# The mix with the values of a graph-attention kernel: one block of four key chunks at the seventh tile of the next pair, in place of two blocks of two chunks

## The chip, the cores and the metric

The kernel runs on one core of one Trainium2 chip. The metric is the device time of one execution in microseconds (us), and the figure of a kernel is the median of its runs.

## The reference

Sixteen images of 512 nodes with 256 features go through one attention layer with eight heads of 32 channels. Cut to what matters:

```
h = maximum(layernorm(x), 0)
q, k, v = h @ Wq + bq, h @ Wk + bk, h @ Wv + bv        # split into 8 heads of 32
scores = q k^T / sqrt(32) + (1 - adj) * -1e9           # adj: 512 x 512, shared by all images
attn = softmax(scores)
out = x + (attn v) @ Wo + bo
```

All of it is float32. The part that the change touches is `attn v`, the mix of the probabilities with the values.

## The kernel before, in words

**Work and tiles.** An image is a slot of the program. Its attention is cut into 32 tiles: eight heads (two groups g of four) times four blocks of 128 queries. A tile is 128 queries of one head against all 512 keys, a 128x512 piece. Tile u of the slot is called tile u; eight consecutive tiles (four heads, two query blocks) are a pair of head tiles, or pair for short, so a slot has pairs 0 to 3.

**One tile's way through the engines.** PE (TensorE) makes the scores in one matmul (L649) into one of three PSUM banks. DVE adds the mask, negates and takes the row extreme in one pass (`mask_tile`, L453). ACT takes the exponential and sums the rows (`exponentials`, L333). PE transposes the 128x512 probabilities in four 128x128 transposes (`turn`, L665) into one of two PSUM buffers, and ACT copies them to SBUF (`take_turned`, L343), except at tiles 3 and 5 of a pair, where DVE does (L464). Once all eight tiles of a pair are turned and copied, PE mixes them with the values: for each of the four key chunks k it issues one matmul of each of the four heads, 32 output rows each, side by side (`mix`, L682). A matmul of float32 operands appears as two records, so a chunk is eight records and a block of two chunks is sixteen.

**What sets the order.** Every engine runs its instructions in the order in which they are written; there is no planner. The order is a table by tile number: `slot` of PE (L792 to L815) does, at tile u, the scores of tile u+3, then the mix chunks that are due, then the turn of tile u, then any piece of the neighbouring images. ACT at tile u does the exponential of tile u+2 and the copy of tile u (L368 to L387); DVE at tile u does the mask of tile u+3 and then its other work (L519 to L559). `MIX_AT` (L55) says at which tile of a pair each of the chunks 0 to 3 of the pair before is mixed. The pieces: at tile 1 the reciprocals of the image before (L691), at 3 and 4 the transposes of the next image's h (L698), at 7 to 12 and 21 to 26 its projections to q and k (L705), at 14 to 19 the output projection of the image before (L716), at 20 reciprocals again, at 27 to 31 the next image's v (L716), two pieces of them at tile 28. Tiles 0, 2, 5, 6 and 13 have no piece.

**Waits around the mix.** The first chunk waits for the copies of the pair's last tile, for v, and, for pairs 0 and 2, for `divided`, the DVE multiplication (L503) that empties `ps_mixed`. That division stands at DVE's tiles 24 and 8 (`DIVIDE_AT`, L67) and waits for the mix of pairs 1 and 3. A copy of a turned tile waits for the mix of the pair two before it (`mixed`). `turn` of tile u waits for the exponential of tile u and the copy of tile u-2 (L660 to L663). The scores of tile u+3 wait for the mask of tile u (L637).

**Ends of the slots.** At its tile 31, DVE masks the tile 34 (tile 2 of the next slot), inverts the row sums (L488), spreads them (L494), and adds the bias to v (L483); at tile 0 it masks tile 3 of the next slot. Slots 1 to 14 are seven rounds of a hardware loop of two slots each (L176 to L182), so that six slot ends have a jump back. In the last slot the last pair is mixed in one piece after tile 31, four chunks in a row (L838, L839), into another PSUM place.

The lines that the prediction's steps touch:

```
MIX_AT = (4, 4, 7, 7)
...
for k in range(R):
    if u % PAIR == MIX_AT[k]:
        if u >= PAIR:
            mix(b, par, u // PAIR - 1, k, first)
        elif not first:
            mix(b - 1, 1 - par, PAIRS - 1, k, False)
turn(b, u, first)
```

Of the kernel before, what the change touches and what calls it, by code (L numbers as in the profile page):

```python
# [51 lines left out]


RECIP_1, TURN_H, Q_0, K_0, OUT_0, OUT_1, RECIP_0, Q_1, K_1, V_0, V_1 = 0, (1, 2), 3, 4, 5, 6, 7, 8, 9, 10, 11
MIX_AT = (4, 4, 7, 7)  # L55
RECIP_AT = (20, 1)
TURN_H_AT = (3, 4)
Q_AT = ((7, 8, 9), (21, 22, 23))
# [12 lines left out]
def graph_attention(nc, x, adj, wq, bq, wk, bk, wv, bv, wo, bo, out):  # L71
# [13 lines left out]
    with ExitStack() as ctx:  # L85
# [532 lines left out]
        def _(pe):  # L618
# [173 lines left out]
            def slot(b, par, first, last):  # L792
                for u in range(TILES):
# [3 lines left out]
# [3 lines that stand above are left out]
# [77 lines left out]
```

## Time and profile before

| | |
|---|---|
| Runs | 756.19 us median (755.98, 756.19, 757.7) |
| Profiled execution | span 757.6 us; the run of 757.7 us is the one beside it |
| PE, PE weight load | 728.6 us (96%), 560.1 us (74%) |
| ACT, DVE, POOL | 641.3 us (85%), 608.9 us (80%), 178.3 us (24%) |
| Chain that ended last | PE 88%, issue 5%, ACT 4%, DVE 1%, DMA 1% |
| Mix in `ps_mixed` (L682) | 2016 records, 134.9 us of PE, 16% of the chain |
| Mean granted TensorE clock | 0.986 |

A row of the lines view is a group of like instructions: its busy time in all, the mean of one in ns, and the idle time of its engine just before them with what ended it. A row of the timeline is: start in us, length in us, engine, line, what is written and read, how many instructions were merged, and in brackets the idle time before with its releaser. Matmuls overlap, so the distance from start to start tells what one costs, not its length. PEld is the weight load of PE.

### The profile page before, as it was taken

To read this page: it belongs to the slowest core of one execution; us is meant where nothing else is said; L and a number is where in the kernel's file an instruction comes from. 1 tells how busy PE (TensorE), PEld (TensorE's weight loads), DVE (VectorE), ACT (ScalarE), POOL (GpSimd) and SP (SyncE) were. 2 spreads that over 40 slices of the span, in tenths; PEclk is the share of its full clock that TensorE was granted. 3 is DMA by queue.
4 is the path that set the end of the run, shared out by engine and by line. 5 is a ranking of instruction groups with operands and counts; after the bars stand their busy time and mean duration, and the time that the engine had idled before them with its cause. 6 is when DMAs were issued, how large, how long until landed. Compare 5 with 4: busy or idle time off the path is not lost.

```text
span 757.6 us, 21087 instructions
## 1 busy us (share of the span) xinstructions
PE 728.6 (96%) x6080; PEld 560.1 (74%) x6080; DVE 608.9 (80%) x1650; ACT 641.3 (85%) x1539; POOL 178.3 (24%) x147
## 2 busy tenths in 40 slices
PE   7899999989999899998999999998999989999997
PEld 7667777767777677776777777776777777777775
DVE  5888878878788788877889778886888868797875
ACT  2698989879898798987899788997988979888995
POOL 1213222132411223221232311324122232121300
PEclk9999999999999999999999999999999999999999
DMA  6764466544466454566445565454565444655520
GB/s 208 173 150 117 99 161 141 138 109 109 126 141 161 106 122 109 128 163 143 106 113 129 132 142 139 107 130 114 131 145 133 116 111 117 168 112 118 133 59 29
DMA packets 48283, 96.36 MB, mean 127 GB/s; under 512 B 9872, under 2 KB 11152, under 8 KB 48016
## 3 DMA queue, kind: packets, MB, share of 16 engines
q1 hardware_dynamic: 47168, 93.36, 50.9%
q8 instruction: 67, 1.10, 0.7%
q10 hardware_dynamic: 976, 1.31, 0.6%
q14 instruction: 72, 0.59, 0.2%
HBM read 19.14 MB, written 8.39 MB: 36 GB/s over the span
## 4 chain that ended last, share of the span: by engine, by line
PE 88%; issue 5%; ACT 4%; DVE 1%; DMA 1%; POOL 0%; DVEq 0%; ACTq 0%; POOLq 0%
PE ps_turned L665 30%; PE ps_mixed L682 16%; PE ps_scores L649 15%; PE ps_misc L705 12%; PE ps_misc L716 11%; ACT probs L333 2%; PE ps_misc L698 2%; PE ps_misc L691 2%; ACT probsT L343 1%; DMA x_in<-in_x_dram 1%; DVE masked L453 0%; PE ps_scores L821 0%; PE ps_scores L644 0%; PE ps_scores L682 0%; PE ps_misc L849 0%
## 5 line engine op out<-in xcount | busy, mean ns | idle before, releaser
L453 DVE CUSTOM_DVE_ANT_0 masked<-ps_scores,mask 128x512 f32<-128x512 f32 x512 | 347.1, 685 | 129.2 <-PE ps_scores L649 85.2
L333 ACT ACTIVATE probs<-masked,negmax 128x512 f32<-128x512 f32 x512 | 371.6, 727 | 43.6 <-DVE negmax L453 26.0
L665 PE MATMUL ps_turned<-ident,probs 128*128 128x128 f32 x2048 | 319.4, 279 | 6.6 <-ACT probsT L343 5.8
L665 PEld LDWEIGHTS ps_turned<-ident,probs 128*128 128x128 f32 x2048 | 246.0, 142 | 103.1 <-issue 53.4
L343 ACT COPY probsT<-ps_turned 128x512 f32<-128x512 f32 x384 | 223.0, 581 | 48.6 <-PE ps_turned L665 46.4
L649 PE MATMUL ps_scores<-stack 128*128 128x512 f32 x508 | 218.2, 429 | 13.8 <-issue 12.9
L682 PE MATMUL ps_mixed<-probsT,v 128*32 128x256 f32 x2016 | 134.9, 385 | 0.0
L294 POOL TENSOR_TENSOR attnT<-attn_full,attnT 128x512 fp32r<-128x512 f32 x31 | 40.1, 1294 | 319.5 <-DVE attnT L511 319.5
L649 PEld LDWEIGHTS ps_scores<-stack 128*128 128x128 f32 x508 | 97.2, 191 | 23.6 <-issue 14.8
L333 ACT ACTIVATION_READ_ACCUMULATOR probs<-masked,negmax 128x1 f32 x512 | 99.7, 195 | 0.0
L286 POOL TENSOR_TENSOR split<-full,split 128x512 fp32r<-128x512 f32 x60 | 78.4, 1317 | 69.7 <-DVE split L479 69.7
L682 PEld LDWEIGHTS ps_mixed<-probsT,v 128*32 128x32 f32 x2016 | 52.6, 109 | 56.4 <-issue 32.6
L464 DVE COPY probsT<-ps_turned 128x512 f32<-128x512 f32 x128 | 87.8, 686 | 1.0 <-PE ps_turned L665 1.0
L705 PE MATMUL ps_misc<-hT,w_q 128*128 128x512 f32 x192 | 67.2, 434 | 1.5 <-ACT full L358 0.8
L705 PE MATMUL ps_misc<-hT,w_k 128*128 128x512 f32 x192 | 67.1, 434 | 0.0
L716 PE MATMUL ps_misc<-w_o,attnT 128*128 128x256 f32 x360 | 64.6, 301 | 0.0
L716 PE MATMUL ps_misc<-w_v,hT 128*128 128x256 f32 x384 | 64.1, 297 | 0.0
L716 PEld LDWEIGHTS ps_misc<-w_v,hT 128*128 128x128 f32 x384 | 50.3, 189 | 0.4 <-ACT full L358 0.4
L716 PEld LDWEIGHTS ps_misc<-w_o,attnT 128*128 128x128 f32 x360 | 48.4, 189 | 0.0
L280 POOL TENSOR_TENSOR residual<-residual,bias_o 128x1024 f32<-128x1024 f32 x16 | 38.4, 2400 | 35.7 <-DMA residual<-in_x_dram 35.7
L453 DVE DVE_READ_ACCUMULATOR2_ANT negmax<- 128x1 f32 x512 | 42.4, 83 | 0.0
L274 POOL TENSOR_SCALAR variance<-meanvar 128x4 f32<-128x4 f32 x16 | 3.7, 230 | 136.1 <-DVE meanvar L429 136.1
(57 smaller groups left out, 498.5 us busy)
## 6 DMA issues: line engine op xcount, KB each, us to landing
stack<-split SPq DMA_DIRECT2D x512, 128.0 KB, 2.4
x_in<-in_x_dram SPq DMA_DIRECT2D x16, 512.0 KB, 3.3
residual<-in_x_dram SPq DMA_DIRECT2D x16, 512.0 KB, 3.3
out_dram<-residual SPq DMA_DIRECT2D x32, 256.0 KB, 2.9
probsT<-in_adj_dram ACTq DMA_DIRECT2D x1, 1024.0 KB, 9.4
probsT<-in_L_gnn_Wq_dram SPq DMA_DIRECT2D x1, 256.0 KB, 4.6
probsT<-in_L_gnn_Wk_dram SPq DMA_DIRECT2D x1, 256.0 KB, 7.0
probsT<-in_L_gnn_Wv_dram SPq DMA_DIRECT2D x1, 256.0 KB, 4.9
```

What stands on the lines that cost most here:

```text
L280: pool.tensor_tensor(residual[:, par], residual[:, par], bias_o[:].unsqueeze(1).to_broadcast([P, R, D]), ALU.add).then_inc(residual_made, 1)
L286: pool.tensor_tensor(split[:, c, 2 * i + 1], full[:, i], split[:, c, 2 * i].bitcast(F32), ALU.subtract).then_inc(split_made, 1)
L294: pool.tensor_tensor(attnT[:, 1, g], attn_full[:, g], attnT[:, 0, g].bitcast(F32), ALU.subtract).then_inc(attn_lo_made, 1)
L333: act.activation(probs[:, w % RING], masked[:, w % RING], ACT.Exp, scale=-1.0, bias=negmax[:, w:w + 1], accum_out=sums[:, par, w:w + 1]).t ...
L343: act.copy(probsT[:, grain % 4, j], ps_turned[:, u % 2]).then_inc(turned_out_act, 1)
L453: dve.tensor_tensor_reduce(out=masked[:, w % RING], in0=ps_scores[:, w % SCORE_BANKS], in1=mask[:, r], scale=-1.0, scalar=HUGE, op0=ALU.ad ...
L464: dve.tensor_copy(probsT[:, grain % 4, j], ps_turned[:, u % 2]).then_inc(turned_out_dve, 1)
L649: pe.matmul(ps_scores[:, w % SCORE_BANKS], stack[:, par, GROUP * g + j, 0, r * P:r * P + P], stack[:, par, GROUP * g + j, 1], start=True, ...
L665: last = pe.transpose(ps_turned[:, u % 2, k], probs[:, u % RING, k * P:k * P + P], ident[:])
L682: last = pe.matmul(place[HD * j:HD * j + HD], v[:, par, k, head * HD:head * HD + HD], probsT[:, 2 * half:2 * half + 2, j, k], start=(k == ...
L705: last = pe.matmul(bank(place), w[:, w_part, c, half * P:half * P + P], hT[:, h_part, c], start=(part == 0 and c == 0), stop=(part == 2 an ...
L716: last = pe.matmul(bank(place)[:, i * D:i * D + D], left[:, left_part, c, r * P:r * P + P], w[:, w_part, c], start=(part == 0 and c == 0), ...
```

## The change

The table that places the four chunks gets one value for all of them. Each chunk still issues the same four matmuls. At tiles 4, 7, 12, 15, 20, 23, 28 and 31 of a slot PE now mixes nothing, and at tiles 6, 14, 22 and 30 it mixes four chunks in a row, between the scores of tile u+3 and the turn of tile u.

```diff
--- before.py
+++ after.py
@@ -52,7 +52,7 @@
 RECIP_1, TURN_H, Q_0, K_0, OUT_0, OUT_1, RECIP_0, Q_1, K_1, V_0, V_1 = 0, (1, 2), 3, 4, 5, 6, 7, 8, 9, 10, 11
-MIX_AT = (4, 4, 7, 7)
+MIX_AT = (6, 6, 6, 6)
 RECIP_AT = (20, 1)
 TURN_H_AT = (3, 4)
```

## Rows read from the trace of the kernel before

**Rows 1.** The page, busy time of the engines (part 1).
```profile
PE 728.6 (96%) x6080; PEld 560.1 (74%) x6080; DVE 608.9 (80%) x1650; ACT 641.3 (85%) x1539; POOL 178.3 (24%) x147
```
**Rows 2.** The waits of all engines, those of PE and its weight load.
```profile
PEld ps_turned L665 <- issue: 53.4, 136, 0.5
...
PEld ps_mixed L682 <- issue: 32.6, 118, 0.4
...
PE ps_scores L649 <- issue: 12.9, 6, 2.3
...
PE ps_turned L665 <- ACT probsT L343: 5.8, 15, 0.7
```
**Rows 3.** Timeline of PE at tiles 15 and 16 of one slot.
```profile
317.53 0.40 PE L649 MATMUL ps_scores<-stack 128*128 128x512 f32 x1
317.86 1.07 PE L682 MATMUL ps_mixed<-probsT,v 128*32 128x256 f32 x16
318.86 0.66 PE L665 MATMUL ps_turned<-ident,probs 128*128 128x128 f32 x4
319.27 0.72 PE L716 MATMUL ps_misc<-w_o,attnT 128*128 128x256 f32 x4
319.83 0.39 PE L649 MATMUL ps_scores<-stack 128*128 128x512 f32 x1
...
320.97 0.39 PE L649 MATMUL ps_scores<-stack 128*128 128x512 f32 x1
```
**Rows 4.** Timeline of PE at the end, a block of two chunks and one of four.
```profile
746.99 1.07 PE L682 MATMUL ps_mixed<-probsT,v 128*32 128x256 f32 x16
747.99 0.66 PE L665 MATMUL ps_turned<-ident,probs 128*128 128x128 f32 x4
...
749.37 1.93 PE L682 MATMUL ps_scores<-probsT,v 128*32 128x256 f32 x32 [0.28 <-issue]
751.23 0.97 PE L849 MATMUL ps_misc<-w_o,attnT 128*128 128x256 f32 x6
```
**Rows 5.** Timeline of ACT behind tile 15: copy, exponential.
```profile
319.56 0.59 ACT L343 COPY probsT<-ps_turned 128x512 f32<-128x512 f32 x1 [0.35 <-PE ps_turned L665]
320.04 0.72 ACT L333 ACTIVATE probs<-masked,negmax 128x512 f32<-128x512 f32 x1
```
**Rows 6.** Timeline of PE across a slot end: scores 34, turns 3 and 7.
```profile
296.33 0.39 PE L649 MATMUL ps_scores<-stack 128*128 128x512 f32 x1
...
301.88 0.66 PE L665 MATMUL ps_turned<-ident,probs 128*128 128x128 f32 x4 [0.42 <-ACT probsT L343]
...
307.89 0.66 PE L665 MATMUL ps_turned<-ident,probs 128*128 128x128 f32 x4
```
**Rows 7.** Timeline of DVE and ACT across that slot end.
```profile
297.64 0.25 DVE L488 RECIPROCAL recip<-sums 128x16 f32<-128x16 f32 x1
297.92 1.37 DVE L494 COPY recip_wide<-recip 128x512 f32<-128x512 f32 x1
299.22 0.68 DVE L483 TENSOR_TENSOR v<-ps_misc,bias_v 128x512 f32<-128x512 f32 x1
299.82 0.68 DVE L453 CUSTOM_DVE_ANT_0 masked<-ps_scores,mask 128x512 f32<-128x512 f32 x1
300.54 0.72 ACT L333 ACTIVATE probs<-masked,negmax 128x512 f32<-128x512 f32 x1 [0.42 <-DVE negmax L453]
301.26 0.57 ACT L343 COPY probsT<-ps_turned 128x512 f32<-128x512 f32 x1
```
**Rows 8.** Timeline of PE and DVE, scores and the mask of them with DVE idle.
```profile
286.70 0.39 PE L649 MATMUL ps_scores<-stack 128*128 128x512 f32 x1
...
287.27 0.69 DVE L453 CUSTOM_DVE_ANT_0 masked<-ps_scores,mask 128x512 f32<-128x512 f32 x1 [1.59 <-PE ps_scores L649]
```
**Rows 9.** Busy time and granted clock, first tiles after two jumps back (us, PE, PEld, DVE, ACT, POOL, PEclk, DMA, GB/s).
```profile
162.40:168.13 5.73, 5.36 (x45) 3.89 (x45) 4.48 (x14) 5.07 (x13) 0.00 (x0) 1.00 0.76 166
345.19:351.81 6.62, 6.62 (x45) 5.29 (x45) 5.08 (x14) 5.63 (x13) 0.00 (x0) 0.74 0.79 175
```

## The prediction

> **What bounds the kernel now.** The page comes first: PE is busy for 96% of the span, ACT for 85%, DVE for 80% [rows 1]. Busy alone would not settle it, since matmul records overlap, so I read the waits next. PE itself waited for ACT's copies 15 times, 5.8 us in all, and six times for its own instruction stream, 12.9 us, at the six jumps back [rows 2]. Nothing else of size holds PE, so it is the bound nearly everywhere, and a change in PE's own work counts in full wherever the others keep up. The same view has a second message: the weight loads of the turns sat idle 53.4 us and those of the mix 32.6 us with nothing to wait for but issue, in 136 and 118 places, about as many as there are mix blocks (63 pairs times two is 126) [rows 2]. So something is paid at the borders of a block. "Nothing to tell from no change" is 0.3% below, 2.3 us.
>
> **Part 1, the borders of a block.** What two chunks cost in the stream is read from start to start. Tile 15 has a block and a piece: scores to scores is 319.83 - 317.53 = 2.30 us. Tile 16 and 17 have a piece and no block: 320.97 - 319.83 = 1.14 us. A block of two chunks costs 1.16 us [rows 3]. What four chunks in a row cost is in the same trace, in the last slot: the 16-record block takes 1.00 us from its start to the start of what follows, the 32-record block 751.23 - 749.37 = 1.86 us [rows 4]. The second two chunks add 0.86 us, not 1.16, so 0.30 us of each block is its two borders. The change merges two blocks of each of 63 pairs (the 64th, the last, was already one block and stays): 63 x 0.30 = 18.9 us at most. The bounds of this term are 0 (the price goes with the chunks after all) and 0.30 a pair; I take 0.30, since the four-chunk row is the same code on the same shapes, and only the PSUM place differs.
>
> The Trainium skill has two rules that pull apart here. "TensorEngine Tiling (Array Packing)", Key Properties, says that changing the tiling mode drains the engine; the mix uses four column tiles and everything around it the whole array, so by that rule two of four changes of mode per pair go, and the sum falls as above. The same page, Instruction Overhead, puts a fixed cost on every matmul; by that alone the 16 matmuls of a pair cost the same in one block or in two, and the sum is zero. The rows on the two lengths of block agree with the first.
>
> **Part 2, who starves behind a block of 1.86 us.** The turn of tile u stands behind the block, ACT's copy behind the turn, and the next exponentials behind the copy. ACT's round of one tile is exponential 0.72 (301.26 - 300.54) plus copy 0.48 (320.04 - 319.56), so 1.20 us; 0.72 at the two tiles that DVE copies [rows 5, 7]. PE's round is 1.14 with a piece. Over the seven tiles between two blocks, PE with pieces needs about 8 us and ACT about 5 x 1.20 + 2 x 0.72 + 1 of other copies = 8.4. ACT falls behind by half a microsecond and then gets a block of 1.86 us in which to catch up. When the block starts, ACT still owes at most two rounds and an exponential, 3.1 us less what passed since the last turn, 0.7, so 2.4 us; the copy behind the block can start 1.86 + 0.70 = 2.56 us after it starts [rows 3, 4, 5]. ACT goes idle for a moment and comes out with everything done; the next turn that needs its new copy is two tiles later, 2.3 us, and the copy is done 1.2 us after the turn. So at tiles 14 and 22, with pieces before and behind, I charge no wait. DVE there has 0.6 us of mask per tile and its small extras; the mask of tile u+4 comes later by the longer block, but the exponential that needs it stands two rounds away. 16 slots x 2 pairs x 0.30 = -9.6 us.
>
> No DMA is issued from PE, ACT or DVE inside the slots, and nothing is moved past SP's or POOL's instructions. The division at DVE's tiles 24 and 8 gets its mix one tile earlier, the next pair's first chunk needs it two tiles later than now, and the copies of the next pair but one wait for a mix that lies one tile earlier. None of these waits can get worse.
>
> **Part 3, the slot ends.** Here the pairs mixed at 28 and 31 (now 30) and at 4 and 7 of the next slot (now 6) meet. Between tile 30 and tile 6, five tiles have short or no pieces, and DVE has its heaviest round. Take the scores of tile 34 as zero; they are at 296.33 [rows 6]. Before, the two chunks at tile 31 stood behind these scores, and DVE did its round meanwhile; turn 3 then came at 301.88, 5.55 us later, and it waited: for ACT's copy at 301.26, behind the exponential at 300.54, behind the mask at 299.82 [rows 6, 7]. Afterwards four chunks stand in front of these scores. A block of four costs 1.16 + 0.86 = 2.02 us there and tile 28 no longer has its 1.16: +0.86 us ahead of zero. Behind zero, the chain on DVE starts from the scores: 0.57 until the mask starts (287.27 - 286.70, where DVE was idle as it will be here) [rows 8], mask 0.60, reciprocal 0.28, spreading 1.30 (299.22 - 297.92), v 0.60, mask 0.60, hand-over 0.12, exponential 0.72, copy 0.57: 5.4 us until turn 3, where PE alone would be there at 5.55 - 1.16 - 0.42 = 4.0 [rows 6, 7]. So the block that left tile 31 gives back only 5.55 - 5.4 = 0.15 us, not 1.16. From turn 3 to turn 7 took 6.01 us [rows 6] and loses its 0.30 in full, as ACT has just time enough with no block at tile 4. Together +0.86 - 0.15 - 0.30 = +0.41 us at each such slot end, where the merging alone would give -0.60. The bounds are -0.60 (DVE's spreading is short, it ran 1.37 us here) and +0.86 (nothing comes back); I take +0.41, from the rows. There are nine slot ends without a jump: 9 x 0.41 = +3.7 us.
>
> At the six with a jump back, PE stands still about 2.1 us for its instructions (12.9 / 6) [rows 2]; DVE's chain ends in that time, and both merges count in full: 6 x 0.60 = -3.6 us. The last slot's last merge falls where PE waits for ACT anyway: 0.
>
> **Part 4, the clock.** After five of the six jumps the granted clock fell to its lower level, 1.2 GHz, as in the second row: the first tiles took 6.62 us at 0.74 where the jump without a fall shows 5.73 us at 1.00 [rows 9]. One fall costs 0.9 us. What PE did before it is the pause at the jump, and that stays. Whether a shorter loop meets it as often, no row tells: between none left (-4.5 us) and a sixth (+0.9 us) I take no change.
>
> **Sum.** -9.6 + 3.7 - 3.6 = -9.5 us against the profiled execution's 757.7 us, of which the span is all but 0.1: 748.2 us. The median of the runs shown lies 1.5 us below that execution, so 746.7 us.
>
> **Rival 1, the full saving.** The waits at the slot ends are absorbed, because POOL runs beside DVE's spreading copy at another time and it shrinks. Then 63 x 0.30 counts: 756.2 - 18.9 = 737.3 us. For it: PE waited in only 15 places. Against it: the chain through the mask is there in the rows. Chance 0.12.
>
> **Rival 2, no saving at the borders.** The 0.30 us is an artefact of where the four-chunk block stood, behind a pause and in another PSUM place. Then only the slot ends count, where Part 3 without its 0.60 gives +1.0 us: 756.2 + 9 x 1.0 = 765 us at worst, and 756 us if the waits are also smaller. Against it: 118 idle stretches of the weight load right in front of the blocks [rows 2]. This is also what the Trainium skill's fixed cost per matmul would bring. Chance 0.08, half of it within 0.3%.
>
> **Rival 3, slower: ACT starves behind every block.** After a block the turns run at PE's pace and ACT's copy cannot follow, so PE waits at the second turn behind each block, as it did at turn 3 for 0.42 us [rows 6]. It decides from 0.30 us a pair on; the end is the whole extra length of the block, 0.86 us. At 0.5 us a pair: 756.2 + 63 x (0.5 - 0.3) = 768.8 us. For it: ACT's round of 1.20 us is longer than PE's 1.14, and PSUM holds only two turned tiles. Against it: the two tiles of eight that DVE copies, and ACT's 15% of idle time. Chance 0.12.
>
> **How the numbers follow.** The forecast has 0.68: its own range is 741 (slot ends at no cost to one half, fewer falls of the clock) to 754 (slot ends at +0.86, 4 us more, a wait or two elsewhere). Rival 1 0.12, rival 2 0.08, rival 3 0.12. The range of 8 in 10 runs from 738 to 757: it takes in all of the forecast and most of rival 1's side, and leaves out rival 3. Faster by over 0.3% is the forecast but for 0.03, and rival 1: 0.77. Within 0.3%: 0.03, half of rival 2 and a light form of rival 3: 0.09. Slower: the rest, 0.14.
>
> **What would show it.** In the profile of the changed kernel: 32-record blocks of 1.93 us with 1.86 us to the next turn; a tile with block and piece at 3.16 us from scores to scores (2.30 + 0.86); issue waits of the turns' weight loads near 27 us instead of 53.4, since half the blocks are gone; PE's busy time about 15 us lower; waits of the turns for ACT above 5.8 us, at tile 3 of the slots without a jump, with turn 3 5.4 us behind scores 34; no waits of PE at tiles 15 to 17 and 23 to 25. I am wrong if the 32-record block takes near 2.14 us (rival 2), or if turns behind tiles 14 and 22 wait for ACT (rival 3).

## The result and the profile after

The changed kernel takes 760.06 us in the median of 10 runs (756.72 to 764.69), the kernel before 757.04 us in 10 runs, the three shown above among them. The ratio is 1.0051 with a 95% interval of 1.0028 to 1.0075: half a per cent slower, where I had forecast 746.7 us and at most 757.0.

The page of the changed kernel, its span and the busy time of the engines (part 1, as [rows 1]):

```profile
span 759.0 us, 21087 instructions
PE 715.8 (94%) x6080; PEld 565.4 (74%) x6080; DVE 608.8 (80%) x1650; ACT 631.8 (83%) x1539; POOL 178.0 (23%) x147
```

PE is busy 12.8 us less than in [rows 1], and the span is 1.4 us longer. So the work on PE shrank as forecast, and some 14 us of new idle time came in. The timeline of PE at tile 14 and behind it shows the block itself:

```profile
316.58 0.48 PE L649 MATMUL ps_scores<-stack 128*128 128x512 f32 x1
316.99 1.93 PE L682 MATMUL ps_mixed<-probsT,v 128*32 128x256 f32 x32
318.85 0.66 PE L665 MATMUL ps_turned<-ident,probs 128*128 128x128 f32 x4
319.27 0.71 PE L716 MATMUL ps_misc<-w_o,attnT 128*128 128x256 f32 x4
319.81 0.40 PE L649 MATMUL ps_scores<-stack 128*128 128x512 f32 x1
```

From the block to the turn it is 318.85 - 316.99 = 1.86 us, the figure of the last block of [rows 4]. The waits view has what is new, beside [rows 2]:

```profile
PEld ps_turned L665 <- issue: 29.0, 82, 0.4
PEld ps_mixed L682 <- issue: 17.1, 63, 0.4
PE ps_turned L665 <- ACT probsT L343: 13.5, 28, 1.6
PE ps_scores L649 <- issue: 11.5, 5, 2.9
PEld ps_misc L705 <- DVE residual L516: 9.7, 14, 0.9
PE ps_misc L705 <- DVE residual L516: 6.4, 13, 0.6
```

The idle time at the borders has halved. Two waits have grown or come: the turns wait for ACT 28 times instead of 15, and the projection at L705 waits for DVE's addition of the output projection (L516) in 14 slots, for which the waits of the kernel before have no row. The forecast has no term for that second wait.

To see where the time went I read PE's timeline from scores to scores over each quarter of a slot. "Tiles 8 to 15" is from the scores issued at tile 8 to those issued at tile 16. The sums are over slots 1 to 14, the single values are those of the slots without a disturbance (where even and odd slots differ, both):

```
                 tiles 0-7           8-15                16-23                 24-31
                 one slot   sum      one slot   sum      one slot       sum    one slot   sum
before           9.85       146.4    10.98      153.7    11.36          159.0  11.91      180.7
after            10.18      148.9    10.68      149.6    11.73, 11.96   165.4  11.65      175.4
```

Sums of the outer quarters hold the six jumps back and the falls of the clock; their single values don't. Tiles 8 to 15 lost the forecast 0.30 us per slot (-4.1 us in all). Tiles 24 to 31 and 0 to 7 together lost 2.8 us. Tiles 16 to 23 gained 6.4 us where -4.2 was forecast. The rest, +1.9 us, lies in the first and the last slot (34.09 us to 34.99 over tiles 8 to 31 of the first, 28.49 to 29.61 over tiles 0 to 23 of the last), -0.7 us at the start and +0.5 us at the tail: -4.1 - 2.8 + 6.4 + 0.9 + 1.1 - 0.7 + 0.5 = +1.3 us, the difference of the two spans but for rounding.

What holds PE at tile 21 stands in the timeline of the changed kernel, PE and DVE together (rows of other work left out):

```profile
325.52 0.39 PE L649 MATMUL ps_scores<-stack 128*128 128x512 f32 x1
...
326.17 0.42 DVE L420 BATCH_NORM_STATS2 bn<-x_in 128x6 f32<-128x256 f32 x1
326.50 0.67 DVE L453 CUSTOM_DVE_ANT_0 masked<-ps_scores,mask 128x512 f32<-128x512 f32 x1
...
327.10 0.69 DVE L516 TENSOR_TENSOR residual<-ps_misc,residual 128x512 f32<-128x512 f32 x1
...
327.84 0.74 PE L705 MATMUL ps_misc<-hT,w_q 128*128 128x512 f32 x2 [0.38 <-DVE residual L516]
```

and in the kernel before, the same place:

```profile
324.39 0.39 PE L649 MATMUL ps_scores<-stack 128*128 128x512 f32 x1
324.71 1.07 PE L682 MATMUL ps_mixed<-probsT,v 128*32 128x256 f32 x16
...
325.97 0.69 DVE L516 TENSOR_TENSOR residual<-ps_misc,residual 128x512 f32<-128x512 f32 x1
...
327.23 0.70 PE L705 MATMUL ps_misc<-hT,w_q 128*128 128x512 f32 x2
```

The q piece of tile 21 overwrites the PSUM place of the output projection's second half, so it waits until DVE has added that half to the residual (L772). DVE does that at its tile 20, behind the mask of tile 23. Before, the block at tile 20 stood between the scores of tile 23 and the q piece, which came 2.84 us after those scores; the addition began 1.58 us after them and was done in time. Without the block PE is there after 1.7 us (325.52 to 326.86 for turn 21, and 0.36 for the turn), but DVE begins the addition at 327.10, the same 1.58 us after the scores as before, and PE stands for 0.6 us. DVE is not later than it was; PE is earlier.

The fences show an even slot. In the odd slots of the loop the addition begins 1.81 us after those scores, in both kernels, so the cover was 0.57 us in even slots and 0.34 us in odd ones, which fits the two values of the table. Slot 14 has no statistics to take (no image is left to load): its addition begins 1.25 us after the scores, PE waits 0.06 us and the quarter takes 11.41 us. Slot 13, outside the loop, takes 11.76 us.

### The profile page after: what moved, and what is told of

Its sections match the earlier page's. It is cut to its first block, busy times and chain, and to the rows that moved or that the text cites. A ratio compares the mean times of both kernels' runs of the same rounds, so it can differ in the third digit from the quotient of the medians.

```text
span 759.0 us, 21087 instructions
## 1 busy us (share of the span) xinstructions
PE 715.8 (94%) x6080; PEld 565.4 (74%) x6080; DVE 608.8 (80%) x1650; ACT 631.8 (83%) x1539; POOL 178.0 (23%) x147
## 4 chain that ended last, share of the span: by engine, by line
PE 77%; issue 10%; DVE 8%; ACT 3%; DVEq 1%; DMA 1%; POOL 0%; ACTq 0%; POOLq 0%
PE ps_turned L665 25%; PE ps_mixed L682 15%; PE ps_scores L649 12%; PE ps_misc L705 12%; PE ps_misc L716 8%; DVE masked L453 2%; PE ps_misc L698 2%; ACT probs L333 2%; DVE bn L420 2%; DVE residual L516 1%; ACT probsT L343 1%; PE ps_misc L691 1%; DVE negmax L453 1%; DMA x_in<-in_x_dram 1%; DVE probsT L464 0%
## 5 line engine op out<-in xcount | busy, mean ns | idle before, releaser
L665 PE MATMUL ps_turned<-ident,probs 128*128 128x128 f32 x2048 | 315.7, 277 | 14.4 <-ACT probsT L343 13.5
L682 PE MATMUL ps_mixed<-probsT,v 128*32 128x256 f32 x2016 | 121.8, 382 | 0.0
L333 ACT ACTIVATION_READ_ACCUMULATOR probs<-masked,negmax 128x1 f32 x512 | 103.2, 202 | 0.0
L682 PEld LDWEIGHTS ps_mixed<-probsT,v 128*32 128x32 f32 x2016 | 59.1, 109 | 49.5 <-issue 17.1
L705 PE MATMUL ps_misc<-hT,w_q 128*128 128x512 f32 x192 | 67.8, 437 | 8.4 <-DVE residual L516 6.4
L705 PE MATMUL ps_misc<-hT,w_k 128*128 128x512 f32 x192 | 67.2, 435 | 0.0
L479 DVE CAST split<-full 128x512 fp32r<-128x512 f32 x64 | 39.1, 611 | 1.1 <-ACT full L355 0.9
```

The lines of the kernel that those rows point to most:

```text
L333: act.activation(probs[:, w % RING], masked[:, w % RING], ACT.Exp, scale=-1.0, bias=negmax[:, w:w + 1], accum_out=sums[:, par, w:w + 1]).t ...
L479: dve.tensor_copy(split[:, c, 2 * i], full[:, i]).then_inc(hi_made, 1)
L665: last = pe.transpose(ps_turned[:, u % 2, k], probs[:, u % RING, k * P:k * P + P], ident[:])
L682: last = pe.matmul(place[HD * j:HD * j + HD], v[:, par, k, head * HD:head * HD + HD], probsT[:, 2 * half:2 * half + 2, j, k], start=(k == ...
L705: last = pe.matmul(bank(place), w[:, w_part, c, half * P:half * P + P], hT[:, h_part, c], start=(part == 0 and c == 0), stop=(part == 2 an ...
```

## The experiments

Theory A at this point: the 0.30 us are real everywhere, and in tiles 16 to 23 they are eaten by the wait for the addition, which the blocks at tiles 15 and 20 had covered. Theory B: a block of four chunks starves the other engines as such, and the wait is only where that shows first. Every ratio is to the kernel before on the same chip. Differences to the changed kernel are of medians from different batches of runs, in which the kernel before lay between 755.57 and 757.04 us, so a difference of 1 or 2 us of that kind says nothing.

**Statistics moved behind tile 20.** DVE is relieved of 1.0 us ahead of the addition.

```diff
 MIX_AT = (6, 6, 6, 6)
-STATS_AT = (14, 16, 18, 19)
-VARIANCE_AT = 21
+STATS_AT = (21, 22, 23, 23)
+VARIANCE_AT = 24
```

> The changed kernel with DVE's four statistics of the image after next moved from tiles 14, 16, 18, 19 to tiles 21 to 23 and their aggregation from 21 to 24, so that DVE reaches the second addition of the output projection (L516, tile 20) about 1.0 us earlier. Theory A (the saving of 0.30 us a pair is real and is eaten because DVE, without the blocks at tiles 15 and 20 beside it, is late with that addition, for which the q piece at tile 21 waits): that wait (6.4 us in PE and 9.7 us in its weight loads) goes to about nothing, scores to scores over tiles 16 to 23 falls from 11.73 to 11.99 us to 11.0 to 11.1 in slots 1 to 14, and the time falls by 9 to 12 us against the changed kernel, to some 749. Theory B (a block of 1.86 us starves the others wherever it stands, and the wait for DVE is only where it shows first): the wait moves to the next operation, the stretch stays above 11.5 us, the time falls by under 3 us.

Measured: 752.86 us, ratio to before 0.9963 (0.994 to 0.9985), 7.2 us under the changed kernel. Tiles 16 to 23 take 11.41 us in every slot of 1 to 14, as in slot 14 of the changed kernel. Of the two rows of the wait, that of PE is gone and this one is left:

```profile
PEld ps_misc L705 <- DVE residual L516: 4.1, 14, 0.3
```

The wait shrank and did not go: 0.35 us a slot are left over 11.06. The direction is theory A's, the size short of it.

**The control.** The same move in the kernel before.

> The control: the kernel before with the same move of DVE's statistics. Theory A: PE does not wait for the addition there now (no such row in its waits), so tiles 16 to 23 stay at 11.36 us and the time within 0.3% of before. If it falls by 9 us or more as well, the move is worth something by itself and does not explain what the change lost.

Measured: 755.97 us, ratio 0.9998 (0.9979 to 1.0016); tiles 16 to 23 stay at 11.36 us. The move is worth nothing where the addition is covered.

**The block cut in two at the same tile.**

```diff
-                    for k in range(R):
+                    for k in range(0, 2):
                         if u % PAIR == MIX_AT[k]:
                             ...
                     turn(b, u, first)
+                    for k in range(2, R):
+                        if u % PAIR == MIX_AT[k]:
+                            ...
```

> The changed kernel with the block cut in two at the same tile: chunks 0 and 1 in front of the turn of the tile, chunks 2 and 3 behind it. Same place, same work, two more borders. If the borders cost 0.30 us a pair, tiles 8 to 15 go from 10.68 back to 10.98 us in slots 1 to 14, and the time rises where PE is the bound: by 4 us from that stretch alone, by 19 us if everywhere, less where the others have more room (up to 8 us less). If the saving came from the place and not from the borders, tiles 8 to 15 stay at 10.68 us.

Measured: 775.56 us, ratio 1.0264 (1.023 to 1.0298), 15.5 us over the changed kernel. In undisturbed slots the quarters are 10.51, 11.02, 12.07 and 11.96 us: each has 0.31 to 0.34 us more than the changed kernel. The work and the tile are the same, so the borders are what costs. The price came back in every quarter, also where I thought others might have room. So the saving was not one of place.

**All four chunks at the eighth tile.**

```diff
-MIX_AT = (6, 6, 6, 6)
+MIX_AT = (7, 7, 7, 7)
```

> One block of four chunks at the eighth tile of the pair (7, 15, 23, 31). Theory A: in the stretch of tiles 15 to 21 DVE has the whole block of 1.86 us beside it from tile 15 on and one PE tile less of 1.14 us before the q piece at 21, so the wait for the addition is 0 to 0.2 us instead of 0.6 to 0.85; the time comes out 5 to 9 us under the changed kernel. Theory B: the block is as long, so the time is within 3 us of the changed kernel.

Measured: 758.55 us, ratio 1.0036 (1.0018 to 1.0054), 1.5 us under the changed kernel by the medians, a difference that batches alone can make. The wait for the addition is the same to a tenth (6.4 us in PE, 9.7 us in the weight loads), and tiles 16 to 23 take 11.76 and 11.97 us. My expectation of theory A missed, and the number is the one that I had written for theory B: a block at 15 instead of 14 does not help DVE. What counts is the block at tile 20, between the scores of tile 23 and the q piece, and both kernels lack it. This and the 0.35 us left above turned the eye from DVE's backlog to its order at tile 20.

**The addition in front of the mask.** DVE's order at tile 20 in the changed kernel, nothing else. Two lines are added above, so the lines of PE are two higher here.

```diff
+                    if u == OUT_AT[1][-1] + 1 and not first:
+                        take_y(b - 1, 1 - par, 1)
                     if not last or ahead < TILES:
                         mask_tile(b, ahead)
                     ...
-                    for half in range(2):
+                    for half in range(1):
                         if u == OUT_AT[half][-1] + 1 and not first:
```

> The changed kernel with DVE's order at tile 20 changed: the second addition of the output projection (L516) in front of the mask of tile 23 instead of behind it; the statistics stay where they are. With the late statistics the stretch of tiles 16 to 23 ended at 11.40 us and not at 11.06, and I read the 0.34 us that are left as the fixed chain scores of tile 23, mask, addition, q piece. Theory A1 (that chain): the wait of the q piece for the addition goes from 16.1 us (both queues together) to under 2 us, the stretch falls to 11.1 to 11.3 us, the time to 748 to 752. Theory A2 (only DVE's backlog counts): the addition comes 0.6 us earlier at most, and the wait moves to the mask of tile 23 or 24 and shows as waits of turns or scores of the same size; the stretch stays near 11.7.

Measured: 749.94 us, ratio 0.9912 (0.9891 to 0.9934), 10.1 us under the changed kernel. Tiles 16 to 23 take 11.12 us in even slots and 11.36 in odd ones. Of the wait of the projections for the addition, 6.4 us in PE and 9.7 us in the weight loads, this row is left, and nothing in PE:

```profile
PEld ps_misc L707 <- DVE residual L516: 1.4, 6, 0.2
```

The timeline of this kernel at tiles 20 and 21:

```profile
321.73 0.39 PE L651 MATMUL ps_scores<-stack 128*128 128x512 f32 x1
...
322.71 0.67 DVE L516 TENSOR_TENSOR residual<-ps_misc,residual 128x512 f32<-128x512 f32 x1
...
323.30 0.68 DVE L453 CUSTOM_DVE_ANT_0 masked<-ps_scores,mask 128x512 f32<-128x512 f32 x1
323.44 0.73 PE L707 MATMUL ps_misc<-hT,w_q 128*128 128x512 f32 x2
...
324.02 0.72 ACT L333 ACTIVATE probs<-masked,negmax 128x512 f32<-128x512 f32 x1 [0.84 <-DVE negmax L453]
```

The addition starts 0.98 us after the scores of tile 23 instead of 1.58 us, and the q piece comes 1.71 us after them, PE's own pace, instead of 2.32. Theory A1 holds. The mask starts 0.6 us later against the scores (1.57 us instead of 0.98 us), and it is ACT that waits longer for it, 0.84 us; the same exponential waited 0.24 us in the changed kernel. PE doesn't wait for it.

**Both edits.**

> Both edits on the changed kernel: the statistics behind tile 20 and the addition ahead of the mask. Theory A: nothing holds PE in tiles 16 to 23 any more, the stretch is at 11.06 to 11.1 us (11.36 less the 0.30 of the borders), and the time is 3 to 5 us under the kernel with the late statistics alone (752.9), so 748 to 750. If the block itself starves somebody, the stretch stays at 11.3 or above.

Measured: 748.51 us, ratio 0.9898 (0.9858 to 0.9938). Tiles 16 to 23 take 11.09 us in all 14 slots, within 0.03 us of 11.36 - 0.30. The whole saving of that quarter is there, with blocks of 1.86 us on both sides. That is against theory B.

**One pair at a time, in the kernel before.** Here the table has a row for each eighth of a slot, so that only some pairs are merged:

```diff
-MIX_AT = (4, 4, 7, 7)
+MIX_AT = ((4, 4, 7, 7), (6, 6, 6, 6), (4, 4, 7, 7), (4, 4, 7, 7))
...
-                        if u % PAIR == MIX_AT[k]:
+                        if u % PAIR == MIX_AT[u // PAIR][k]:
```

> The kernel before with only one of the four pairs merged: tiles 12 and 15 into 14; 4, 7, 20, 23, 28, 31 as before. Theory A: tiles 8 to 15 take 10.68 us, tiles 16 to 23 stay at 11.36 us, because the block at tile 20 still stands between the projection and the q piece; about 4.5 us under before. If the block that left tile 15 is what makes DVE late, the stretch 16 to 23 rises by 0.3 us or more and before's time is not beaten.

Measured: 752.44 us, ratio 0.9938 (0.9915 to 0.996). Tiles 8 to 15 take 10.68 us, tiles 16 to 23 take 11.39: the block may leave tile 15 at no price. As expected of theory A.

> The kernel before with only tiles 20 and 23 merged into 22. Theory A: the block at tile 20 was the cover of the addition, so the wait for it appears here in most of its size: tiles 16 to 23 at 11.4 to 11.9 us instead of 11.06, nothing elsewhere; time 0 to 7 us above before. If that wait needs both moves, the stretch is at 11.06 us and the time 4 us under before.

Measured: 761.29 us, ratio 1.0064 (1.0044 to 1.0083). Tiles 16 to 23 take 11.74 and 11.96 us, as in the changed kernel, and the wait is all there:

```profile
PEld ps_misc L705 <- DVE residual L516: 9.8, 14, 0.9
PE ps_misc L705 <- DVE residual L516: 6.4, 13, 0.6
```

This one pair holds the whole loss of the quarter. The cover was the block at tile 20 and not the one at 15; my theory A of the first runs had named both.

> The kernel before with only tiles 4 and 7 merged into 6. At the start of a slot ACT and DVE are behind, and the block at tile 4 gives them time. Theory C (at the start of a slot ACT and not PE sets the pace, so a saving on PE comes back as a wait of the turns for ACT): tiles 0 to 7 take 9.7 to 9.95 us in the slots without a jump, against 9.85 before, and 9.3 to 9.6 instead of 8.74 in the last slot; the time is within 0.3% of before. If the saving counts there (my forecast of the slot end), tiles 0 to 7 take 9.55 us and the time is 4 us under before.

Measured: 753.78 us, ratio 0.9975 (0.9958 to 0.9992), a little under before. Tiles 0 to 7 take 9.72 us instead of 9.85 in undisturbed slots, and in the last slot 9.15 instead of 8.74. Neither side of the expectation holds whole: less than half of the 0.30 us counts. The waits of the turns' weight loads for ACT's exponential rose from 9.7 us to 12.0 us; that the rest went there is argued from that row and was not tried.

> The kernel before with only tiles 28 and 31 merged into 30. Theory C: tiles 24 to 31 take 11.65 instead of 11.91 us, since PE is the bound there; the block that left tile 31 no longer covers DVE's inversion, spreading and addition of v, so turn 3 of the next slot waits longer for ACT and tiles 0 to 7 rise from 9.85 to 10.1 or more; together 0 and the time within 0.3% of before. If the slot end costs as I forecast (+0.41 us for both merges), tiles 24 to 31 and 0 to 7 together rise by 0.7 us at nine slot ends, 6 us.

Measured: 756.67 us, ratio 1.0015 (0.9994 to 1.0035). Tiles 24 to 31 take 11.62 us instead of 11.91, tiles 0 to 7 take 10.31 instead of 9.85: -0.29 and +0.46. The wait of the turns for ACT, against 5.8 us in [rows 2]:

```profile
PE ps_turned L665 <- ACT probsT L343: 15.1, 26, 1.7
```

So in slots without a disturbance the slot end loses 0.17 us by this pair and gains 0.13 by the other, 0.04 us together; the changed kernel has 10.18 + 11.65 against 9.85 + 11.91, 0.07 us. Theory C's direction holds, with a small loss where it said nothing.

**Merged only where it pays.** Blocks of four at 14 and 22, the addition first, the slot ends as before.

> Blocks of four chunks only at tiles 14 and 22, two blocks each at 4 and 7, 28 and 31 as before, and the addition ahead of the mask at tile 20. Theory A with what the stretches showed (all merged: tiles 0 to 7 went from 9.85 to 10.18 us in undisturbed slots, tiles 24 to 31 from 11.91 to 11.65, so the slot end as a whole lost 0.07 us and gained nothing from two merges): the stretches are 9.85, 10.68, 11.1 to 11.35 and 11.91 us, the last slot's first tiles 8.74 instead of 9.48, and the time is within 3 us of the kernel with all merged and the addition first (749.9), likelier below it: 747 to 750. If merging at the slot ends does bring 0.60 us each, this kernel is 8 us slower than that one.

Measured: 749.57 us, ratio 0.9917 (0.9896 to 0.9939), the same as with all pairs merged (749.94). Quarters of 9.85, 10.69, 11.12 and 11.36, 11.93 us, as laid out. Merging at the slot ends is worth nothing, either way.

**The control of the addition first**, in the kernel before.

> The control: the kernel before with the addition ahead of the mask at tile 20 and nothing else. Theory A: PE does not wait for the addition there, so the stretch of tiles 16 to 23 stays at 11.36 us and the time within 0.3% of before. If the time falls by 6 us, the edit is worth something by itself and says nothing of the change.

Measured: 757.14 us, ratio 1.0016 (0.9994 to 1.0037), tiles 16 to 23 at 11.36 us. So the gain of the faster versions is that of the merged blocks, which the edit sets free. Six versions lie under the kernel before by more than their intervals. The three fastest have 748.51, 749.57 and 749.94 us, about 1% under before; the first has the widest interval, and the runs do not rank them. The pair at 14 alone gave 0.6% with no edit of DVE.

## Why the prediction was wrong

**Part 1, the borders: right.** 0.30 us a pair, read from the last block of the trace of before, held in the stretch where PE alone sets the pace (10.98 to 10.7 us in all 14 slots), and cutting the block in two cost 0.31 to 0.34 us a quarter. The issue waits of the turns' weight loads went to 29.0 us (27 forecast), the block to its 1.86 us, the busy time of PE down by 12.8 us (15 forecast). Rival 2 is out.

**Part 2, tiles 14 and 22: this is the step that failed.** I charged no wait and -9.6 us. The sentence that failed is "So at tiles 14 and 22, with pieces before and behind, I charge no wait." What stands around it follows only the round of the tiles, scores, mask, exponential, turn, copy, and asks of the moved blocks only what they hold up. What the block at tile 20 hid was not a term at all. The pieces of the neighbouring images share two PSUM banks, and the q piece at tile 21 waits for the addition that DVE has behind the mask of tile 23. The quarter was to fall by 4.2 us and rose by 6.4; the 10.6 us between them are nearly the whole miss of 12.5 us (forecast -9.5, medians +3.0). I had named no wait of a piece. Nor was rival 3 the right one: it had ACT starve behind every block, priced at 0.5 us a pair and 768.8 us. In slots 1 to 14 PE has no wait for ACT at tiles 15 to 17 and 23 to 25.

**Part 3, the slot ends: right mechanism, sizes off.** Turn 3 waited for ACT through the mask chain as described. The chain was shorter than laid out, since the spreading ran 0.43 us here and not 1.37, and POOL's work was over by then:

```profile
298.96 0.40 PE L649 MATMUL ps_scores<-stack 128*128 128x512 f32 x1
...
300.43 0.43 DVE L494 COPY recip_wide<-recip 128x512 f32<-128x512 f32 x1
...
303.44 0.66 PE L665 MATMUL ps_turned<-ident,probs 128*128 128x128 f32 x4 [0.49 <-ACT probsT L343]
...
309.38 0.60 PE L665 MATMUL ps_turned<-ident,probs 128*128 128x128 f32 x4
```

Turn 3 came 4.48 us after the scores of tile 34 (5.4 forecast), turn 7 10.42 us after them, where I had 5.4 + 5.71 = 11.1. Two terms were mis-sized, in opposite directions. The block that left tile 31 gave back 0.68 us and not 0.15: in slots without a disturbance turn 3 came 5.16 us after the scores in the kernel before. And from turn 3 to turn 7 it took 5.94 us against 6.01, so 0.07 us came off and not the 0.30 "in full". In undisturbed slots the end costs +0.07 us instead of +0.41.

Of the eight slots of 1 to 14 that don't stand behind a jump, four are disturbed in the kernel before: their spreading ran 1.15 to 1.48 us, that of the other four 0.43 to 0.90 us. I had priced the end from one of the disturbed ones (1.37 us). Over all eight the mean of tiles 0 to 7 went from 10.02 to 10.28 us, which the 0.26 us of tiles 24 to 31 pays back. At seven of the nine ends without a jump the spreading ran 0.43 us in the changed kernel. So the shorter copy on which rival 1 rested did come, and its full saving did not: turn 3 waited all the same.

The -0.60 at the six jumps can't be read off by itself, because the falls of the clock and the jumps lie in the same tiles; the two outer quarters together gave -2.8 us where I had about 0. For the first and the last slot I forecast some -0.6 us each and they took +0.9 and +1.1: the last slot has no pieces of a next image, its turns wait for ACT, and tiles 0 to 7 went from 8.74 to 9.48 us, tiles 8 to 15 from 9.85 to 10.53. That is rival 3's mechanism, in the last slot. In the first slot about half of it is the q piece of tile 21 again, which there waits for ACT's copy of the reciprocals (L769): PE's idle time before it was 0.76 us and is 1.24 us.

**Part 4, the clock.** Behind the jumps the granted clock fell four times in place of five in the two profiles. At 0.9 us a fall [rows 9] that helped the changed kernel, so it is no reason for its being slower.

**The sum's base.** I took the run of 757.7 us for the profiled one. The changed kernel's profiled execution has 760.83 us beside a span of 759.0, and all runs here have 1.75 to 1.96 us around their span, so the profiled execution of before, with its span of 757.6, was more like 759.4 us. That changes nothing in the forecast: 746.7 us is the median of 756.2 less 9.5 either way.

The chance of a slower kernel was 0.14, all of it on rivals 2 and 3, and neither is what made it slower.

## What to carry to other kernels

Merging short runs of a different tile shape on PE saves their borders (0.30 us a merge here), and one merged run in the trace of before priced that rightly. But on an engine at 96%, a block that leaves a place takes its cover with it: list every instruction that stands behind the old place on the same engine, look up each semaphore it waits for, and ask how close that wait was, reused PSUM banks first. Here one wait that had been covered by 0.3 to 0.6 us turned a gain of 1% into a loss of half a per cent, and putting one DVE instruction in front of another gave the gain back.

## What I had not expected of the hardware

The granted clock did not fall behind any jump in the profile of the kernel with the block cut in two (mean 1.00), though PE paused at its jumps there too: six times, 9.4 us in all, 1.8 at the longest. The six pauses of the kernel before, 12.9 us in all and 1.9 to 2.3 each, were followed by a fall five times. Whether the shorter pauses are the reason was not tried, and the length of a pause alone doesn't sort them: in the changed kernel pauses of 2.07 and 2.50 us were followed by no fall and one of 1.95 us was.

A copy of the same shape on DVE (the spreading, L494) took 1.37 us from 297.92 on [rows 7], with POOL's subtraction beside it, and 0.43 us in the fence above, where POOL's had ended at 299.46. POOL's row in the kernel before:

```profile
296.47 2.54 POOL L286 TENSOR_TENSOR split<-full,split 128x512 fp32r<-128x512 f32 x2
```

and in the changed kernel:

```profile
296.94 2.52 POOL L286 TENSOR_TENSOR split<-full,split 128x512 fp32r<-128x512 f32 x2
```

That POOL's work is what lengthens the copy is read from such pairs of rows; no run moved POOL alone.

In the changed kernel one jump back (slot 11) fell so that PE ran on while ACT stood still and DVE behind it, and PE paid for it two turns later:

```profile
530.02 0.72 ACT L333 ACTIVATE probs<-masked,negmax 128x512 f32<-128x512 f32 x1 [2.04 <-PE ps_turned L665]
...
531.23 0.69 DVE L453 CUSTOM_DVE_ANT_0 masked<-ps_scores,mask 128x512 f32<-128x512 f32 x1 [2.26 <-ACT probs L333]
531.36 0.66 PE L665 MATMUL ps_turned<-ident,probs 128*128 128x128 f32 x4 [1.56 <-ACT probsT L343]
```

The releaser that such a row names is then not the cause: ACT stood without an instruction, not for a turn. That reading is argued from the place of the rows at the jump and was not tried by itself.
